# Reordering the head of a fused attention and mixture-of-experts kernel on one NeuronCore: transposed x first on VectorE, zero-fill later, identity multiplications on TensorE

## The chip, the cores and the metric

The kernel runs on one NeuronCore of a Trainium2 chip. The metric is the device time of one execution in microseconds (us), lower is better. Five engines work in parallel and meet at semaphores: TensorE (PE in the rows, with PEld for its weight loads), VectorE (DVE), ScalarE (ACT), GpSimd (POOL) and SyncE (SP), which here issues nearly all DMAs.

## What is computed

The reference is a block over x of shape (8, 128, 128) in f32. Cut to what matters:

```python
def cond(x, type_idx):                    # stage 1, for each of 8 batch entries
    s0, s1, s2 = (relu(x @ share_wi[i]) @ share_wo[i] for i in range(3))
    ea = relu(x @ expert_wi[t]) @ expert_wo[t]            # t = type_idx[b]
    eb = relu(x @ expert_wi[t + 1]) @ expert_wo[t + 1]
    p = softmax(gate_vecs / 0.1)
    e = ea * p[t, t] + eb * p[t, t + 1]
    g = softmax(relu(concat(e, s0, s1, s2)[:, 0] @ gate_w1) @ gate_w2)
    return e * g0 + s0 * g1 + s1 * g2 + s2 * g3

x = x + attention16(cond(x, itok_B_0_2)) @ Wo + bo        # 16 heads of 64
u = adapter_layernorm(x, itok_B_0_8)                      # weights picked per entry
u = u + causal_attention(layernorm(u)) @ c_proj           # 16 heads of 8
u = u + moe_top2(layernorm(u))                            # 8 experts, F = 256
return x + u
```

## The kernel before

The whole block is one program with a stream of instructions written by hand for each engine. Every order of work is fixed in the source; there is no planner. Each stream waits on counted semaphores for the others.

**Stage 1** (the head of the trace) runs fourteen jobs in a fixed list, `jobs`. The batch is split in two groups of four entries (GB = 4). A shared job applies one of the three shared experts to a whole group: four matmuls of 128 by 512 in up() (L486), one for each quarter of the hidden width, four relus, four accumulating matmuls in down() (L504). A picked job applies the two picked experts to one entry: eight matmuls of 128 by 128 in up() (L490), two relus, eight matmuls in down() (L516). The list begins with shared 0, shared 1 and picked 0. TensorE runs up(0), up(1), down(0), up(2), down(1), up(3) and so on. The relus go by turns: those of even number n on ScalarE (L830), those of odd n on VectorE (relu, L998 to L1002); shared job 0 has n = 0 to 3, shared job 1 has 4 to 7, picked job 0 has 8 and 9. The four PSUM banks of the hidden values serve n modulo 4, so matmul n waits for relu n - 4. An f32 matmul leaves two records in the trace, a transpose one.

**The input.** SyncE loads x in two halves (L290, L292), between and behind them the two weight tensors of shared expert 0 (L291, L293), then the indices (L294, L295). It waits for the indices (L296) and goes on with the weights of shared expert 1 (L319, L320) and the picked experts. ScalarE issues three small loads: the type indices for all partitions, the gate vectors and bo (L819 to L821).

**TensorE's head.** Once the identity is there (id_done), TensorE transposes the eight entries of x, each half as soon as it has landed, into banks 6 and 7 (L464). Then up(0) waits for both loads of shared expert 0 and for xT_done, the copy of the transposed half from PSUM to SBUF.

**VectorE's head** (L975 to L996), in this order: wait for the small loads; a cast of the indices (L976), a maximum and a subtraction on the gate vectors (L977, L978), which lets ScalarE take the exponential (L824); the two copies of xT (L981); the rest of the softmax, the one-hot masks and the picked gate weights wab (L983 to L993); then xTw, xT scaled by these weights, in two multiplications of 1024 elements, one for each of the two picked experts, over all eight entries (L996, xTw_done 1 and 2). After these come the relus of the jobs. A picked job's up() waits for xTw_done.

**GpSimd's head** (L384 to L405): the identity, constants, the causal mask, the rank table, then zero-fill of two k tiles of 2048 elements (L397) and of four v tiles of 544 (L399), counted by pad_done, then a wait for the loads of x, Wo and bo and the sum of x and bo (L404). The k tiles are first written by evac_k (L1084, waits for pad_done 2), the v tiles later (L1246, pad_done 6).

**Later stages** overlap by entry: 16-head attention, adapter and layer norms, causal attention with split precision, routing and the mixture of experts. The change does not touch them.

Of the kernel before, what the change touches and what calls it, by code (L numbers as in the profile page):

```python
# [16 lines left out]
ALU = mybir.AluOpType  # L17
# [3 lines left out]
P = 128  # L21
# [9 lines left out]
def build_program(nc, x, itype, ilang, exp_wi, exp_wo, sh_wi, sh_wo, gate_vecs, gate_w1, gate_w2,  # L31
# [11 lines left out]
    GB = 4  # L43
# [3 lines left out]
    with ExitStack() as ctx:  # L47
        def sb(name, shape, dt=F32):
            return ctx.enter_context(nc.sbuf_tensor(name, shape, dt))

        def sem(name):
            return ctx.enter_context(nc.semaphore(name))

        bank = [ctx.enter_context(nc.psum_tensor(f"bank{i}", [P, 512], F32)) for i in range(8)]
# [27 lines left out]
        hid = [hid_all[:, i * 512:(i + 1) * 512] for i in range(8)]  # L82
# [5 lines left out]
        ident = sb("ident", [P, P])  # L88
# [9 lines left out]
        xT = sb("xT", [P, B, P])  # L98
        xTw = sb("xTw", [P, 2, B, P])
# [11 lines left out]
        wab = sb("wab", [P, 2, B])  # L111
# [60 lines left out]
        xT_psum, xT_done, xTw_done = sem("xT_psum"), sem("xT_done"), sem("xTw_done")  # L172
        gv_done, gv_exp = sem("gv_done"), sem("gv_exp")
        up_done, relu_act, relu_dve, down_done = sem("up_done"), sem("relu_act"), sem("relu_dve"), sem("down_done")
# [33 lines left out]
        uses, first_use, job_of = [FC if j[0] == "shared" else 2 for j in jobs], [], []  # L208
# [29 lines left out]
        def at_step(s):  # L238
            return [e if 0 <= e < B else None for e in (s + 1, s, s - 1, s - 2, s - 4, s - 5, s - 6)]

        def hidden_bank(n):
            return bank[n % 4] if n < group_uses else (b_score[1], b_probT[1])[n % 2]
# [4 lines left out]
        def picked_bank(b):  # L247
            return bank[6] if b < GB else b_adapt
# [29 lines left out]
        def relu_sem(n):  # L278
            return relu_act if n % 2 == 0 else relu_dve
# [95 lines left out]
        def _(pool):  # L375
# [17 lines left out]
                            pattern=[[0, HG], [-1, P]], channel_multiplier=1).then_inc(const_done, 1)  # L393
            for e in range(NE):
                g.memset(rank[:, :, e:e + 1], float(NE - e)).then_inc(const_done, 1)
            for s in range(2):
                g.memset(k1[s][:, :, :, :], 0.0).then_inc(pad_done, 1)  # L397
            for s in range(4):
# [31 lines left out]
            for step in range(n_steps):  # L430
                _, n1, _, a, n2, c2, _ = at_step(step)
# [25 lines left out]
        def _(pe):  # L457
            mm = nc.tensor.matmul


            pe.wait_ge(id_done, 1)
            for b in range(B):
                pe.wait_ge(ld_x if b < GB else ld_xb, 16)
                nc.tensor.transpose(bank[6 + b // GB][:, (b % GB) * P:(b % GB + 1) * P], x_all[:, b, :],  # L464
                                    ident[:, :]).then_inc(xT_psum, 1)

            def up(k):
                job = jobs[k]
                if job[0] == "shared":
                    _, grp, i = job  # L470
                    pe.wait_ge(ld_share[i], 32)
                    pe.wait_ge(xT_done, grp + 1)
                else:
                    b = job[1]
                    pe.wait_ge(ld_exp[b % 3], 32 * (b // 3 + 1))
                    pe.wait_ge(xTw_done, 2)
                for j in range(uses[k]):
                    n = first_use[k] + j
                    if n == group_uses:
                        pe.wait_ge(relu_sem(n - 1), n // 2)  # L480
                    elif n == group_uses + 1:
                        pe.wait_ge(shared_out, NS - 1)
                    elif n >= 4:
                        pe.wait_ge(relu_sem(n), (n - (4 if n < group_uses else 2)) // 2 + 1)
                    if job[0] == "shared":
                        last = mm(hidden_bank(n)[:, :], swi[:, i, j * P:(j + 1) * P],  # L486
                                  xT[:, grp * GB:(grp + 1) * GB, :], start=True, stop=True)
                    else:
                        for c in range(FC):
                            last = mm(hidden_bank(n)[:, c * P:(c + 1) * P], ewi[b % 3][:, j, c * P:(c + 1) * P],  # L490
                                      xTw[:, j, b, :], start=True, stop=True)
                    last.then_inc(up_done, 1)

            def down(k):
                job = jobs[k]
                if job[0] == "shared":
                    _, grp, i = job
                    si = grp * NS + i
                    if si >= 2:
                        pe.wait_ge(shared_out, si - 1 if si < NS else si)  # L500
                    for c in range(FC):
                        n = first_use[k] + c
                        pe.wait_ge(relu_sem(n), n // 2 + 1)
                        last = mm(shared_bank(si)[:, :], swo[:, i, c, :], hid[n % 8][:, :],  # L504
                                  start=(c == 0), stop=(c == FC - 1))
                else:
                    b = job[1]
                    if b:
                        pe.wait_ge(expert_out, b)
                    else:  # L510
                        pe.wait_ge(xT_done, 2)
                    for j in range(2):
                        n = first_use[k] + j
                        pe.wait_ge(relu_sem(n), n // 2 + 1)
                        for c in range(FC):
                            last = mm(picked_bank(b)[:, 0:P], ewo[b % 3][:, j, c, :],  # L516
                                      hid[n % 8][:, c * P:(c + 1) * P],
                                      start=(j == 0 and c == 0), stop=(j == 1 and c == FC - 1))
                last.then_inc(down_done, 1)
# [17 lines left out]
            for k in range(group_jobs):  # L537
                up(k)
                if k:
                    down(k - 1)  # L540
            down(group_jobs - 1)
            gate_in(0)
            up(group_jobs)
            gate_out(0)
            up(group_jobs + 1)
            down(group_jobs)

# [269 lines left out]
        def _(act):  # L817
# [14 lines left out]
            def shared_evac(k):  # L832
                _, grp, i = jobs[k]
                act.wait_ge(down_done, k + 1)
                a_(sT[:, i, grp * GB:(grp + 1) * GB, :], shared_bank(grp * NS + i)[:, :],
                   ACT.Copy).then_inc(shared_out, 1)
# [125 lines left out]
        def _(dve):  # L962
            v = nc.vector
# [7 lines left out]
            def bc(ap, n):  # L971
                return ap.unsqueeze(len(ap.shape)).broadcast_to(list(ap.shape) + [n])


            dve.wait_ge(ld_bc, 32)  # L975
            v.tensor_copy(idx_f[:, :], idx_bc[:, :])  # L976
            link(v.tensor_reduce(gvm[:, :], gv[:, :, :], AX.X, ALU.max))  # L977
            v.tensor_tensor(gv[:, :, :], gv[:, :, :], bc(gvm[:, :], E), ALU.subtract).then_inc(gv_done, 1)  # L978
            for half in range(2):
                dve.wait_ge(xT_psum, GB * (half + 1))  # L980
                v.tensor_copy(xT[:, half * GB:(half + 1) * GB, :], bank[6 + half][:, :]).then_inc(xT_done, 1)  # L981
            dve.wait_ge(gv_exp, 1)
            link(v.tensor_reduce(gvm[:, :], gv[:, :, :], AX.X, ALU.add))  # L983
            link(v.reciprocal(gvm[:, :], gvm[:, :]))
# [7 lines left out]
            link(last)  # L992
            link(v.tensor_reduce(wab[:, :, :], wpick[:, :, :, :].rearrange("p j t b -> p j b t"), AX.X, ALU.add))  # L993
            dve.wait_ge(xT_done, 2)
            for j in range(2):
                v.tensor_tensor(xTw[:, j, :, :], xT[:, :, :], bc(wab[:, j, :], P), ALU.mult).then_inc(xTw_done, 1)  # L996

            def relu(n):  # L998
                dve.wait_ge(up_done, n + 1)
                if n >= 8:  # L1000
                    dve.wait_ge(down_done, job_of[n - 8] + 1)
                v.tensor_scalar(hid[n % 8][:, :], hidden_bank(n)[:, :], 0.0, None, ALU.max).then_inc(relu_dve, 1)  # L1002


            def gate_products(grp):
                dve.wait_ge(gate_relu, grp + 1)
# [31 lines left out]
            def relus(k):  # L1038
                for n in range(first_use[k], first_use[k] + uses[k]):
                    if n % 2:  # L1040
                        relu(n)

            def job_out(k):
                if jobs[k][0] == "picked":
                    b = jobs[k][1]
                    dve.wait_ge(down_done, k + 1)
                    v.tensor_copy(eT[:, b, :], picked_bank(b)[:, 0:P]).then_inc(expert_out, 1)

            for k in range(group_jobs):
                relus(k)  # L1050
                if k:
                    job_out(k - 1)
            job_out(group_jobs - 1)
            gate_products(0)
# [236 lines left out]
```

## Time and profile before

| quantity | value |
|---|---|
| device time, median of 3 runs | 370.59 us (369.10 to 371.54) |
| the profiled execution, device time | 369.03 us |
| its span, first to last instruction | 367.1 us |
| mean granted TensorE clock over the span | 0.991 |
| TensorE busy | 331.1 us, 90% of the span |
| VectorE, ScalarE, GpSimd busy | 204.5, 198.0, 116.6 us |

The profile is of one execution. Its span starts at the first instruction; the device time has 1.9 us more around it. All times in rows count from the start of the span. Busy time on an engine that does not end last costs nothing, and a wait counts only where something later waited for it.

### The profile page before, as it was taken

What the parts mean: (1) busy time and instruction counts of PE and PEld (TensorE: products, weight loads), DVE (VectorE), ACT (ScalarE), POOL (GpSimd) and SP (SyncE); (2) the same over time, 40 slices, a digit from 0 to 9 for tenths busy, and PEclk for the clock granted to TensorE, in tenths of its full rate; (3) what the DMA queues carried; (4) which work ended last, traced back from release to release, by engine and by line L of the source; (5) the groups of instructions that cost most, each with busy time, mean ns of one, the idle gap of its engine ahead of it and who ended that gap; (6) DMA issues with size and microseconds to landing.
All of it is one profiled execution on the core that took longest, in us unless ns stands there. A gap on an engine that the chain in (4) does not pass through costs nothing.

```text
span 367.1 us, 7251 instructions
## 1 busy us (share of the span) xinstructions
PE 331.1 (90%) x2372; PEld 253.5 (69%) x2372; DVE 204.5 (56%) x604; ACT 198.0 (54%) x697; POOL 116.6 (32%) x171
## 2 busy tenths in 40 slices
PE   3999999999999879898898998989998889989896
PEld 2456966666797657586586886648677677867796
DVE  3612234624344774857549477686765856663543
ACT  1211123153654545457587586895748569867241
POOL 8000200011222144434645636665235434230100
PEclk9999999999999999999999999999999989999989
DMA  4994670520006011313041131321302132000000
GB/s 127 307 343 122 170 228 3 147 64 0 0 2 229 2 28 56 67 56 68 24 109 27 42 67 27 84 51 46 66 0 75 35 91 35 0 17 0 18 0 16
DMA packets 47657, 26.12 MB, mean 71 GB/s; under 512 B 22788, under 2 KB 44164, under 8 KB 47492
## 3 DMA queue, kind: packets, MB, share of 16 engines
q1 hardware_dynamic: 47188, 25.58, 25.9%
q8 instruction: 20, 0.33, 0.4%
q14 instruction: 17, 0.14, 0.1%
q10 hardware_dynamic: 432, 0.08, 0.1%
HBM read 21.97 MB, written 3.67 MB: 70 GB/s over the span
## 4 chain that ended last, share of the span: by engine, by line
PE 67%; DVE 14%; ACT 9%; issue 6%; DMA 1%; SPq 0%; DVEq 0%; ACTq 0%
PE bank L717 8%; PE bank L582 7%; PE bank L486 6%; PE bank L566 6%; PE bank L504 6%; PE bank L594 5%; PE bank L735 5%; PE bank L618 4%; PE bank L516 4%; PE bank L490 4%; PE bank L569 3%; ACT prob L877 3%; DVE negmax L1068 3%; DVE k L1084 2%; PE bank L609 2%
## 5 line engine op out<-in xcount | busy, mean ns | idle before, releaser
L1068 DVE TENSOR_REDUCE negmax<-bank 128x4 f32<-128x512 f32 x64 | 44.1, 690 | 40.8 <-PE bank L582 24.2
L411 POOL TENSOR_TENSOR prob<-prob,rinv 128x512 f32<-128x512 f32 x32 | 33.3, 1042 | 93.5 <-DVE rinv L1074 93.4
L877 ACT ACTIVATE prob<-bank,negmax 128x128 f32<-128x128 f32 x128 | 45.0, 364 | 25.5 <-DVE negmax L1068 25.5
L886 ACT ACTIVATE probT<-bank 128x512 f32<-128x512 f32 x64 | 37.8, 594 | 4.4 <-PE bank L594 4.2
L582 PE MATMUL bank<-k,q 128*128 128x256 f32 x128 | 34.1, 389 | 2.9 <-ACT prob L877 2.8
L717 PE MATMUL bank<-sT,hid_all 128*128 128x256 f32 x128 | 35.7, 417 | 0.3 <-ACT xTw L905 0.3
L735 PE MATMUL bank<-hid_all,xTw 128*128 128x128 f32 x256 | 35.1, 281 | 0.0
L905 ACT ACTIVATE xTw<-bank 128x512 f32<-128x512 f32 x32 | 19.0, 597 | 29.8 <-PE bank L717 25.7
L735 PEld LDWEIGHTS bank<-hid_all,xTw 128*128 128x128 f32 x256 | 31.9, 192 | 3.6 <-issue 2.4
L1002 DVE TENSOR_SCALAR hid_all<-bank 128x512 f32<-128x512 f32 x20 | 13.8, 692 | 34.2 <-PE bank L486 17.8
L1147 DVE SCALAR_TENSOR_TENSOR sT<-bank,wtok,sT 128x128 f32<-128x128 f32 x64 | 19.4, 345 | 18.8 <-PE bank L735 18.7
L717 PEld LDWEIGHTS bank<-sT,hid_all 128*128 128x128 f32 x128 | 24.4, 208 | 4.8 <-ACT xTw L905 1.7
L582 PEld LDWEIGHTS bank<-k,q 128*128 128x128 f32 x128 | 22.0, 190 | 8.2 <-ACT prob L877 5.0
L411 POOL TENSOR_TENSOR ew<-ew,rinv 128x512 f32<-128x512 f32 x16 | 16.7, 1044 | 31.0 <-DVE rinv L1074 31.0
L877 ACT ACTIVATE ew<-bank,negmax 128x128 f32<-128x128 f32 x64 | 22.7, 373 | 6.9 <-DVE negmax L1068 6.9
L877 ACT ACTIVATION_READ_ACCUMULATOR prob<-bank,negmax 128x1 f32 x128 | 25.9, 203 | 0.0
L877 ACT ACTIVATE sw<-bank,negmax 128x128 f32<-128x128 f32 x64 | 22.7, 379 | 5.1 <-DVE negmax L1068 5.1
L486 PE MATMUL bank<-xT,sw 128*128 128x512 f32 x48 | 24.7, 662 | 0.8 <-ACT hid_all L830 0.7
L830 ACT ACTIVATE hid_all<-bank 128x512 f32<-128x512 f32 x20 | 12.0, 599 | 23.0 <-PE bank L486 13.6
L899 ACT ACTIVATE v<-bank 128x512 f32<-128x512 f32 x16 | 9.6, 598 | 26.4 <-PE bank L569 26.4
L411 POOL TENSOR_TENSOR sw<-sw,rinv 128x512 f32<-128x512 f32 x16 | 16.7, 1044 | 22.0 <-DVE rinv L1074 21.9
L609 PE MATMUL bank<-probT,v 128*64 128x128 f32 x256 | 20.4, 284 | 3.5 <-DVE oT L1092 3.4
(149 smaller groups left out, 676.1 us busy)
## 6 DMA issues: line engine op xcount, KB each, us to landing
ew<-in_L_cond_expert_wi SPq DMA_DIRECT2D x8, 512.0 KB, 3.9
ew<-in_L_cond_expert_wo SPq DMA_DIRECT2D x8, 512.0 KB, 5.2
k_dram<-pieces SPq DMA_DIRECT2D x24, 96.0 KB, 1.7
ew<-q_dram SPq DMA_DIRECT2D x24, 96.0 KB
ew<-k_dram SPq DMA_DIRECT2D x24, 96.0 KB
hid_all<-in_L_ffn_w SPq DMA_DIRECT2D x1, 1024.0 KB, 4.9
sw<-in_L_cond_share_wi SPq DMA_DIRECT2D x3, 256.0 KB, 5.0
sw<-in_L_cond_share_wo SPq DMA_DIRECT2D x3, 256.0 KB, 5.6
```

The costliest lines, as they stand in the source:

```text
L411: g.tensor_tensor(part, part, rinv[t][b % 2][:, heads].unsqueeze(2).broadcast_to([P, HG, P]), ALU.mult).then_inc(norm_done[t], 1)
L486: last = mm(hidden_bank(n)[:, :], swi[:, i, j * P:(j + 1) * P], xT[:, grp * GB:(grp + 1) * GB, :], start=True, stop=True)
L504: last = mm(shared_bank(si)[:, :], swo[:, i, c, :], hid[n % 8][:, :], start=(c == 0), stop=(c == FC - 1))
L566: last = mm(b_proj[:, c * P:(c + 1) * P], w[:, ch * P:(ch + 1) * P], cT[:, b, :], start=True, stop=True)
L582: last = mm(b_score[0][:, c * 256:(c + 1) * 256], q1[b % 2][:, ch, :], k1[b % 2][:, ch, :, :], start=True, stop=True)
L609: last = mm(b_out1[odd * DH1:(odd + 1) * DH1, (ch % 4) * P:(ch % 4 + 1) * P], v1[b % 2][:, head * DH1:(head + 1) * DH1], probT[0][m % 2][: ...
L717: last = mm(hidden_moe(n)[:, c * GM * P:(c + 1) * GM * P], mw1[:, (e * MC + c) * P:(e * MC + c + 1) * P], zT[:, g * GM:(g + 1) * GM, :], s ...
L735: last = mm(moe_bank(k)[:, bb * P:(bb + 1) * P], hM[k % 4][:, (c * GM + bb) * P:(c * GM + bb + 1) * P], mw2[:, e * MC + c, :], start=(c == ...
L877: last = a_(prob[t][b % 2][:, head, :], shown, ACT.Exp, bias=negmax[t][b % 2][:, head:head + 1], accum_out=rowsum[t][b % 2][:, head:head + 1])
L886: a_(probT[t][m % 2][:, :, :], b_probT[t][:, :], ACT.Copy).then_inc(pT_done[t], 1)
L1068: v.tensor_reduce(negmax[t][b % 2][:, g * HG:(g + 1) * HG], shown[:, :].rearrange("p (h k) -> p h k", h=HG), AX.X, ALU.max, negate=True).t ...
L1147: last = v.scalar_tensor_tensor(acc[:, b, :], moe_bank(k)[:, bb * P:(bb + 1) * P], wtok[:, b, e:e + 1], acc[:, b, :], op0=ALU.mult, op1=AL ...
```

## The change

VectorE copies the two halves of xT first, ahead of everything on the gate vectors. relu 1 and relu 3, of shared job 0, come next, ahead of the rest of the softmax and of xTw. xTw is made in four multiplications of 512 elements, the pair for group 0 first, and a picked job of group 0 waits for two of them, one of group 1 for all four. GpSimd waits for all four before it fills k and v with zeros. TensorE multiplies the identity by itself eight times into bank 4, which nothing reads, between id_done and the first transpose.

```diff
@@ gpsimd
             for e in range(NE):
                 g.memset(rank[:, :, e:e + 1], float(NE - e)).then_inc(const_done, 1)
+            pool.wait_ge(xTw_done, 4)
             for s in range(2):
                 g.memset(k1[s][:, :, :, :], 0.0).then_inc(pad_done, 1)
@@ tensor
             pe.wait_ge(id_done, 1)
+            for _ in range(8):
+                mm(bank[4][:, 0:P], ident[:, :], ident[:, :], start=True, stop=True)
             for b in range(B):
                 pe.wait_ge(ld_x if b < GB else ld_xb, 16)
@@ up
-                    pe.wait_ge(xTw_done, 2)
+                    pe.wait_ge(xTw_done, 2 if b < GB else 4)
@@ vector
+            for half in range(2):
+                dve.wait_ge(xT_psum, GB * (half + 1))
+                v.tensor_copy(xT[:, half * GB:(half + 1) * GB, :], bank[6 + half][:, :]).then_inc(xT_done, 1)
             dve.wait_ge(ld_bc, 32)
             v.tensor_copy(idx_f[:, :], idx_bc[:, :])
             link(v.tensor_reduce(gvm[:, :], gv[:, :, :], AX.X, ALU.max))
             v.tensor_tensor(gv[:, :, :], gv[:, :, :], bc(gvm[:, :], E), ALU.subtract).then_inc(gv_done, 1)
-            for half in range(2):
-                dve.wait_ge(xT_psum, GB * (half + 1))
-                v.tensor_copy(xT[:, half * GB:(half + 1) * GB, :], bank[6 + half][:, :]).then_inc(xT_done, 1)
+            def relu(n):
+                dve.wait_ge(up_done, n + 1)
+                if n >= 8:
+                    dve.wait_ge(down_done, job_of[n - 8] + 1)
+                v.tensor_scalar(hid[n % 8][:, :], hidden_bank(n)[:, :], 0.0, None, ALU.max).then_inc(relu_dve, 1)
+
+            relu(1)
+            relu(3)
             dve.wait_ge(gv_exp, 1)
...
             dve.wait_ge(xT_done, 2)
-            for j in range(2):
-                v.tensor_tensor(xTw[:, j, :, :], xT[:, :, :], bc(wab[:, j, :], P), ALU.mult).then_inc(xTw_done, 1)
+            for grp in range(2):
+                part = slice(grp * GB, (grp + 1) * GB)
+                for j in range(2):
+                    v.tensor_tensor(xTw[:, j, part, :], xT[:, part, :], bc(wab[:, j, part], P), ALU.mult).then_inc(xTw_done, 1)
...
             for k in range(group_jobs):
-                relus(k)
                 if k:
+                    relus(k)
                     job_out(k - 1)
```

## Rows read from the trace of the kernel before

**Rows 1.** The page: busy time by engine, and the chain that ended last.

```profile
PE 331.1 (90%) x2372; PEld 253.5 (69%) x2372; DVE 204.5 (56%) x604; ACT 198.0 (54%) x697; POOL 116.6 (32%) x171
...
PE 67%; DVE 14%; ACT 9%; issue 6%; DMA 1%; SPq 0%; DVEq 0%; ACTq 0%
```

**Rows 2.** Windows in the head: length, busy us (records) by engine, granted clock, DMA share, GB/s.

```profile
core 0: us, PE busy (x) PEld busy (x) DVE busy (x) ACT busy (x) POOL busy (x), PEclk, DMA share, GB/s
...
8.49:13.30 4.81, 4.80 (x6) 2.14 (x7) 4.60 (x16) 0.60 (x1) 0.51 (x2) 1.00 0.85 237
13.30:18.00 4.70, 4.70 (x12) 1.98 (x11) 2.25 (x4) 1.79 (x3) 0.00 (x0) 1.00 1.08 340
```

**Rows 3.** Timeline of the head: start, duration, engine, line, operation, count, idle before.

```profile
1.18 0.29 POOL L385 TENSOR_SCALAR_AFFINE_SELECT ident<-ident 128x128 f32<-128x128 f32 x1 [0.25 <-POOL ident L384]
...
2.26 0.51 SPq L293 DMA_DIRECT2D sw<-in_L_cond_share_wo  x1
...
3.48 3.55 POOL L397 MEMSET k<- 128x2048 f32 x2
...
5.59 1.08 PE L464 MATMUL bank<-ident,x_all 128*128 128x128 f32 x4 [5.59 <-DMA x_all<-in_x]
5.65 1.89 DVE L976 CAST idx_f<-idx_bc 128x8 f32<-128x8 int32 x1 [5.65 <-DMA gv<-in_L_cond_gate_vecs]
...
6.96 2.04 POOL L399 MEMSET v<- 128x544 f32 x4
...
7.31 1.11 PE L464 MATMUL bank<-ident,x_all 128*128 128x128 f32 x4 [0.63 <-DMA x_all<-in_x]
...
7.67 1.49 DVE L981 COPY xT<-bank 128x512 f32<-128x512 f32 x2
...
8.43 0.43 SPq L320 DMA_DIRECT2D sw<-in_L_cond_share_wo  x1
8.46 0.50 PEld L486 LDWEIGHTS bank<-xT,sw 128*128 128x128 f32 x2 [0.44 <-DMA sw<-in_L_cond_share_wo]
...
11.20 2.36 DVE L996 TENSOR_TENSOR xTw<-xT,wab 128x1024 f32<-128x1024 f32 x2
...
14.69 0.69 DVE L1002 TENSOR_SCALAR hid_all<-bank 128x512 f32<-128x512 f32 x1 [0.53 <-PE bank L486]
```

**Rows 4.** Line 486 in two short windows: ns min/median/max, first and last start.

```profile
L486 PE MATMUL bank<-xT,sw x2: 1057/1057/1057, 9.5 to 10.3; 128*128 128x512 f32 x2
...
L486 PE MATMUL bank<-xT,sw x3: 592/592/593, 13.6 to 14.5; 128*128 128x512 f32 x3
```

**Rows 5.** DMA issues at 2.26 and at 8.43: size, us from issue to landing.

```profile
sw<-in_L_cond_share_wo SPq DMA_DIRECT2D x1, 256.0 KB, 5.8
...
sw<-in_L_cond_share_wo SPq DMA_DIRECT2D x1, 256.0 KB, 3.0
```

**Rows 6.** Groups of VectorE by line and shape, head: busy us, mean ns.

```profile
L1002 DVE TENSOR_SCALAR hid_all<-bank 128x512 f32<-128x512 f32 x4 | 2.8, 690 | 2.6 <-PE bank L486 2.6
...
L981 DVE COPY xT<-bank 128x512 f32<-128x512 f32 x2 | 1.4, 688 | 0.1
...
L978 DVE TENSOR_TENSOR gv<-gv,gvm 128x12 f32<-128x12 f32 x1 | 0.2, 172 | 0.0
```

**Rows 7.** Timeline around the first picked job.

```profile
20.93 0.19 PEld L490 LDWEIGHTS bank<-xTw,ew 128*128 128x128 f32 x1 [0.24 <-issue]
...
21.36 1.75 PEld L490 LDWEIGHTS bank<-xTw,ew 128*128 128x128 f32 x15 [0.24 <-issue]
```

**Rows 8.** Line 404, the next operation of GpSimd.

```profile
L404 POOL TENSOR_TENSOR x_all<-x_all,bo_bc x1: 2371/2371/2371, 39.3 to 39.3; 128x1024 f32<-128x1024 f32 x1
```

**Rows 9.** The chain in order of time: start, us, what.

```profile
57.55 0.89 PE bank L566 x8
```

**Rows 10.** Windows near the end, columns as in rows 2.

```profile
344.60:348.00 3.40, 1.74 (x14) 1.35 (x13) 2.29 (x9) 0.00 (x0) 0.97 (x2) 1.00 0.15 41
348.00:349.00 1.00, 1.00 (x4) 0.91 (x5) 0.61 (x4) 0.08 (x1) 0.00 (x0) 0.51 0.04 8
...
351.00:352.00 1.00, 1.00 (x8) 0.88 (x6) 0.74 (x5) 0.30 (x2) 0.00 (x0) 0.79 0.00 0
352.00:353.00 1.00, 1.00 (x9) 0.95 (x8) 0.26 (x1) 0.35 (x1) 0.00 (x0) 1.00 0.00 0
```

More of the change, by code:

```diff
@@ L994, in _ @@
             dve.wait_ge(xT_done, 2)
-            for j in range(2):
-                v.tensor_tensor(xTw[:, j, :, :], xT[:, :, :], bc(wab[:, j, :], P), ALU.mult).then_inc(xTw_done, 1)
[L998 to L1002, printed above, removed]
+            for grp in range(2):
+                part = slice(grp * GB, (grp + 1) * GB)
+                for j in range(2):
+                    v.tensor_tensor(xTw[:, j, part, :], xT[:, part, :], bc(wab[:, j, part], P), ALU.mult).then_inc(xTw_done, 1)
             def gate_products(grp):
```

## The prediction

> **What bounds the kernel now.** I read the page's busy shares and its chain first: TensorE is busy for 90% of the span and carries 67% of the chain that ended last [rows 1]. The timeline of the head comes next: TensorE does nothing until 5.59 us, then four transposes, then from 7.31 four more, and L486 begins behind them [rows 3]; from 8.49 it is full [rows 2]. So this change can act in two ways: by moving the 8.49, or by making the matmuls behind it faster. After that only a new wait could matter.
>
> The pace behind 8.49 is the more interesting part. In the two windows on either side of 13.30 the same stream makes six records in 4.81 us, then twelve in 4.70 [rows 2]. Two records of L486 start 0.8 us apart and last 1057 ns at first, later 0.45 apart and 592 ns, for one shape [rows 4]. That is half pace, the 1.2 GHz level, and then the 2.4 GHz level. The column of granted clock says 1.00 in both windows [rows 2], so in the head I go by the pace and not by that column. I put the change at 13.3. TensorE had then been busy without a gap for 4.8 us; before that it had only the transposes. At full clock the 4.8 us would have taken 2.4: **that is all that the clock can give back in the head**.
>
> Why 8.49? The first up() needs three things: all eight transposes, since they stand ahead of it in TensorE's order; the first copy of xT; and both loads of shared expert 0. The second of these lands at 2.26 + 5.8 = 8.06 [rows 3, 5]. The last transpose starts near 8.0 (four in 1.11 us from 7.31, the last with 0.4 of its own length), so the next matmul could start at 8.2. The first copy of xT ran from 7.67 to about 8.36 (two copies in 1.49, 0.69 each [rows 3, 6]) and comes last. It could have run at 6.7, but VectorE was until 7.54 inside a cast of 8 elements that took 1.89 us, while GpSimd was writing zeros to k and v [rows 3]. An operation of 12 elements takes 0.17 us right after [rows 6].
>
> **The change, part by part.**
>
> 1. xT's copies first. The first goes to 6.7 to 7.4, the second to 8.45 to 9.15, behind its transposes. What is late next is TensorE's own row of transposes (8.2) and the load at 8.06. Gain: 8.49 to 8.2, 0.3 us. Bounds: 0 (should the load be the true last: the trace puts the 0.44 us of idle ahead of that weight load down to it [rows 3]) and 0.43 (8.06, should the transposes run at the full clock).
>
> 2. Zero-fill behind the scaled x. 3.55 and 2.04 us of GpSimd [rows 3] move from 3.5 to about 20 us. They issue no DMA. Behind them in its order stands the sum of x and bo at L404, which started only at 39.3, behind a load [rows 8]; 20.3 + 5.6 = 26 is ahead of that. The first reader, the copy of k, comes after the projection matmuls that start at 57.55 [rows 9]. Cost nothing. While the fill runs, VectorE does relu from PSUM; the two copies of xT, from PSUM too, ran beside fills at 688 ns, relu without any at 690 [rows 6], so I charge nothing; the upper bound is one operation held for as long as the cast was, 1.7 us. The Trainium skill (SBUF — State Buffer, Who interferes with whom) says that a VectorE copy or cast in a two-port mode and a GpSimd operation lock each other out, and that an operation with no second SBUF read is left alone; the cast of 1.89 us agrees with the first and the copies of 0.69 with the second. Without the second half of that rule the relus would be held, up to the 1.7 us above.
>
> 3. Softmax of the gate vectors behind the copies. Its first three operations take some 0.5 us from 9.15, so ScalarE's exponential comes near 9.7, before relu 0, which waits for a first matmul that ends between 9.1 (full clock from 8.2) and 10.2 (half). At the full clock relu 0 is up to 0.8 us late by it; its bank is wanted again by the fifth matmul, 3.4 us after the first at the earliest, 11.6. Cost nothing; if the stall of 1.7 us came back there, relu 0 would end at 12.2, and the loss would be 0.6 with the clock up and nothing with it down.
>
> 4. relu 1 and relu 3 ahead of the scaled x. relu 1 gets earlier, relu 3 stays where it was, at 14.69 to 15.4 [rows 3]. Then come the small operations, which ran from 9.16, the end of the copies, to 11.20 [rows 3], 2.0 us: 17.4. Then four multiplications of 512 elements. No row has this form; the nearest are 1.18 us at 1024 elements (two in 2.36 [rows 3]) and 0.17 at 12 [rows 6], which by a straight line gives 0.68; bounds 0.59 (half of the large one) and 1.18 (no shorter at all). I take 0.68: the pair for the first four entries is done at 18.8, all at 20.1. TensorE wants the pair at 20.93, and relu 5, now behind the multiplications at 20.1 to 20.8, for the second half of L490, 21.36 + 0.89 = 22.25 [rows 7]. Margins 2.1 and 1.4 us, so nothing is paid. With a faster clock both sides shift alike, since relu 3 is tied to TensorE. At the bound of 1.18 a multiplication all is done at 22.1, relu 5 at 22.8, and TensorE stands 0.6 us. So part 4 lies between 0 and 0.6; I take 0.
>
> 5. The multiplications of the identity. The identity is ready at 1.18 + 0.29 = 1.47 [rows 3]. Eight f32 multiplications are sixteen records, as the eight of L490 are, in some 1.75 us at the full clock [rows 7]; at half of it 3.5 plus 0.2 of tail. From 1.5 to 5.2: it ends before x arrives at 5.59, so its own cost is nothing. At 0.27 us a record (a transpose with its tail, 1.08 for four [rows 3]) it would reach 5.9 and push the first transposes by 0.3, which the gap of 0.63 ahead of the second half absorbs [rows 3]. Its gain is what it does to the clock: between 0 (the rise comes when it came before) and 2.4 us (the clock is up from 8.2 on). A loss is the third rival. The difficulty is the stretch between 5.2 and 8.2, where TensorE has two groups of four transposes and gaps, just ahead of the matmuls that are to profit. The nearest row for that is at the other end of the trace: after a stretch from 344.60 to 348.00 with 1.74 us of busy time in 3.40, the granted clock is 0.51, still 0.79 on average from 351, and 1.00 from 352 [rows 10]. That speaks for little. I take a quarter, 0.6 us, as what a median of several executions sees, some of which gain and some not.
>
> The Trainium skill (TensorE: Matmul & The Clock Gate, Part 1) says that the slow level is the default and that activity releases it; by that rule alone the burst would pay the whole 2.4. The same page (Part 4) says that transposes do not bring the full clock, and by that the two groups would be no bridge and the 2.4 would go to nearly 0. The trace agrees with the second as far as it goes: the eight transposes were followed by half pace.
>
> Sum against the profiled execution, 369.03 us (span 367.1 and 1.9 around it): 0.3 + 0.6 = 0.9, 368.1. The median of the runs shown is 370.59, 1.56 above that execution, and the same step from it gives **369.7**.
>
> **Rivals.**
> - The clock stays up (0.25). The burst and the transposes together hold it, and the matmuls of shared job 0 run at 0.43 us a record from 8.2. 0.3 + 2.4 = 2.7: 367.9. For it: eight transposes are work too. Against it: the fall at 348 [rows 10]. Shared expert 1 is then wanted at 8.2 + 3.4 = 11.6 and lands at 8.43 + 3.0 = 11.4 [rows 3, 5]; just in time.
> - The change does not do what it says (0.17): the load and the transposes hold the first up(), and the burst leaves no trace in the clock. 0 to 0.2: 370.5. For it: the row that names the load [rows 3].
> - Slower (0.12): the burst raises the clock early, and the sparse stretch 5.2 to 8.2 lets it fall again just as the ups begin, so that the half pace lasts beyond 13.3. At 348 such a fall cost some 3.4 us at half clock, 1.7 us [rows 10]; of it 0.3 comes back by part 1: 370.6 + 1.4 = 372.0. It decides once the rise comes later than 13.9 with the first matmul at 8.2. Against it: the execution shown already had 4.8 us at half pace.
>
> A second source of scatter: the fall at 348 may be gone, or come elsewhere, when everything is shifted by a microsecond; 1.7 us either way.
>
> **How the numbers follow.** Forecast 0.46 with its own range 368.9 to 370.3; rivals 0.25, 0.17, 0.12. The range takes in the first rival and most of the last: 367.5 to 371.6. About 1% (3.7 us) is what a measurement of this kernel can tell from no change. Faster by over 1% needs the first rival and the fall at 348 gone together, 2.7 + 1.7 = 4.4: 0.08. Slower by over 1% needs the last rival, part 4's bound and a further fall, 1.4 + 0.6 + 1.7 = 3.7: 0.03. The rest, 0.89, is within 1%.
>
> **What would show it.** Right: the first copy of xT starts near 6.7; sixteen records on TensorE from 1.5 to some 5.2; the first record of L486 at 8.1 to 8.3; no idle time of TensorE before L490; the fills at about 20. The pace of L486 tells the clock: 0.85 us apart until 13 or so, the burst did nothing; 0.43 from the start, the first rival; 0.43 and then 0.85, the last. Wrong: a first record of L486 at 8.46 or later (the load was the last); L490 waiting for xTw or relu 5 (part 4 mis-sized); transposes later than 5.9.

## The result, and the profile after

| | median | runs | range |
|---|---|---|---|
| before | 369.96 us | 22 | 368.14 to 374.38 |
| after | 367.72 us | 22 | 363.74 to 369.58 |

The ratio is 0.993, 95% interval 0.9911 to 0.995: 1.8 to 3.3 us off, 2.2 by the medians. The ratio leaves out the slow runs, the five of the changed kernel above 369.2 and the one of the kernel before at 374.38, so the 2.2 of all runs is the more cautious figure. The forecast was a step of 0.9. The profiled execution of the changed kernel took 369.58 us, the longest of its 22: its clock fell in four places, as shown below, so it is read for its order and not for its length.

The head of the changed kernel, from the timeline (start, duration, engine, line, operation):

```profile
1.53 3.52 PE L464 MATMUL bank<-ident 128*128 128x128 f32 x16 [1.53 <-POOL ident L385]
...
5.39 0.66 PE L467 MATMUL bank<-ident,x_all 128*128 128x128 f32 x4 [0.34 <-DMA x_all<-in_x]
6.08 0.69 DVE L980 COPY xT<-bank 128x512 f32<-128x512 f32 x1 [6.08 <-PE bank L467]
...
7.22 0.66 PE L467 MATMUL bank<-ident,x_all 128*128 128x128 f32 x4 [1.17 <-DMA x_all<-in_x]
...
7.95 0.43 PEld L489 LDWEIGHTS bank<-xT,sw 128*128 128x128 f32 x2 [0.32 <-DMA sw<-in_L_cond_share_wo]
7.95 8.83 PE L489 MATMUL bank<-xT,sw 128*128 128x512 f32 x16
...
8.52 0.16 DVE L982 CAST idx_f<-idx_bc 128x8 f32<-128x8 int32 x1
...
16.13 2.50 DVE L1010 TENSOR_TENSOR xTw<-xT,wab 128x512 f32<-128x512 f32 x4
...
18.55 1.28 DVE L989 TENSOR_SCALAR hid_all<-bank 128x512 f32<-128x512 f32 x2
18.69 3.55 POOL L398 MEMSET k<- 128x2048 f32 x2 [15.13 <-DVE xTw L1010]
...
19.62 0.19 PEld L493 LDWEIGHTS bank<-xTw,ew 128*128 128x128 f32 x1 [0.24 <-issue]
```

Read against [rows 3]: the sixteen records of the burst end at 5.05, before x is there. The transposes that follow take 0.66 us for four instead of 1.08 and 1.11, so the clock had risen before them, during the burst. The first copy of xT starts at 6.08, the first record of the shared job (L486 before, L489 now) at 7.95 instead of 8.49, and what it waits for is the load of shared expert 0. The cast takes 0.16 us, not 1.89. The four multiplications took 2.50, 0.62 us each, near the 0.68 assumed; the pair that the first picked job needs is ready after half of them, at 17.4, and TensorE comes for it at 19.62, with no wait.

The windows of the same execution (columns as in rows 2) show what the clock did:

```profile
7.00:8.00 1.00, 0.70 (x5) 0.47 (x5) 0.09 (x1) 0.00 (x0) 0.00 (x0) 1.00 0.10 26
8.00:9.00 1.00, 1.00 (x2) 0.48 (x3) 0.92 (x4) 0.02 (x1) 0.00 (x0) 0.53 0.17 35
...
11.00:12.00 1.00, 1.00 (x3) 0.30 (x2) 0.33 (x1) 0.00 (x0) 0.00 (x0) 0.77 0.75 240
12.00:13.00 1.00, 1.00 (x4) 0.47 (x3) 0.36 (x1) 0.47 (x1) 0.00 (x0) 1.00 1.04 358
248.00:249.00 1.00, 1.00 (x7) 1.00 (x6) 0.00 (x0) 0.01 (x1) 0.10 (x1) 0.50 0.00 0
326.00:327.00 1.00, 1.00 (x4) 0.82 (x3) 0.86 (x6) 0.02 (x1) 0.25 (x1) 0.50 0.00 0
350.00:351.00 1.00, 0.91 (x3) 0.19 (x1) 0.83 (x5) 0.99 (x2) 0.00 (x0) 0.50 0.00 0
```

At 8.0, right when the ups begin, the granted clock falls to 0.5, and it is back before 12. That is the mechanism of the third rival, in this one execution, but not its outcome: it asked for half pace beyond 13.3. Three more falls come near 247, 325 and 349. Over the 22 runs the mean granted clock goes with the time: two runs at 1.0 took 363.74 and 363.87, one at 0.991 took 365.95, most at 0.986 took 367.3 to 369.3, those at 0.981 took 369.3 to 369.6. So the length of one execution cannot weigh a microsecond. That left two questions: what gave the 2.2, and what the burst does on average.

### The profile page after: what moved, and what is told of

It reads as the page before. It is cut to its first block, busy times and chain, and to the rows that moved or that the text cites. A ratio compares the mean times of both kernels' runs of the same rounds, so it can differ in the third digit from the quotient of the medians.

```text
span 367.6 us, 7268 instructions
## 1 busy us (share of the span) xinstructions
PE 333.4 (91%) x2372; PEld 257.2 (70%) x2388; DVE 203.5 (55%) x606; ACT 197.9 (54%) x697; POOL 116.6 (32%) x171
## 4 chain that ended last, share of the span: by engine, by line
PE 66%; DVE 14%; ACT 10%; issue 7%; DMA 2%; SPq 0%; DVEq 0%; ACTq 0%
PE bank L720 7%; PE bank L585 7%; PE bank L489 6%; PE bank L569 6%; PE bank L507 6%; PE bank L597 5%; PE bank L738 5%; PE bank L621 5%; PE bank L519 4%; PE bank L493 4%; PE bank L572 3%; ACT prob L880 3%; DVE negmax L1075 3%; DVE k L1091 2%; PE bank L612 2%
## 5 line engine op out<-in xcount | busy, mean ns | idle before, releaser
L720 PE MATMUL bank<-sT,hid_all 128*128 128x256 f32 x128 | 34.8, 410 | 0.3 <-ACT xTw L908 0.3
L489 PE MATMUL bank<-xT,sw 128*128 128x512 f32 x48 | 24.0, 644 | 0.8 <-ACT hid_all L833 0.7
L1091 DVE COPY k<-bank 64x512 f32<-64x512 f32 x32 | 21.9, 684 | 2.6 <-PE bank L569 1.4
```

The source lines that it names most:

```text
L720: last = mm(hidden_moe(n)[:, c * GM * P:(c + 1) * GM * P], mw1[:, (e * MC + c) * P:(e * MC + c + 1) * P], zT[:, g * GM:(g + 1) * GM, :], s ...
L1091: last = v.tensor_copy(k1[b % 2][rows, 4 * half:4 * half + 4, odd, :], b_proj[rows, :].rearrange("p (c k) -> p c k", c=4))
```

## The experiments

All ratios are to the kernel before, timed on the same chip in the same batch. Each batch ran on a chip of its own, so times of two batches are compared with care.

**First batch: the parts apart.** The theory was that the burst's effect on the clock gives most of it; the rival, that the reordering does. First the changed kernel without the burst:

```diff
             pe.wait_ge(id_done, 1)
-            for _ in range(8):
-                mm(bank[4][:, 0:P], ident[:, :], ident[:, :], start=True, stop=True)
```

> The changed kernel without the eight identity multiplications; reordering and late zero-fill stay. Theory C (the burst's effect on the clock is most of the gain of 2.2 us): 0.2 to 0.6 us below the kernel before, ratio 0.998 to 1.000; first record of the first shared job at 8.0 to 8.3, its records 0.85 us apart until some 11.5 to 15. Theory R (the reordering is most of the gain): 1.5 to 2.2 us below, ratio 0.994 to 0.996.

Measured: 368.25 us against 370.24, ratio 0.9944 (0.9926 to 0.9963). Rival R's number. Then the burst alone, put into the kernel before:

```diff
             pe.wait_ge(id_done, 1)
+            for _ in range(8):
+                mm(bank[4][:, 0:P], ident[:, :], ident[:, :], start=True, stop=True)
```

> The kernel before with the eight identity multiplications alone; VectorE's and GpSimd's order as before. Theory C: 1.4 to 2.0 us below the kernel before, ratio 0.995 to 0.996; the transposes run at the full clock (four in 0.66 us instead of 1.1), but the first copy of xT still starts behind the cast at 7.5 to 7.7, so the first shared record stays at 8.4 or later. Theory R: within 0.4 us of the kernel before.

Measured: 370.45, ratio 0.9988 (0.996 to 1.0016): nothing that can be told. The interval only just reaches the 0.996 of theory C, and the run without the burst is well outside of C's range: theory C fell. Its timeline holds the reason for both results:

```profile
3.48 3.55 POOL L397 MEMSET k<- 128x2048 f32 x2
...
5.63 3.37 DVE L978 CAST idx_f<-idx_bc 128x8 f32<-128x8 int32 x1 [5.63 <-DMA gv<-in_L_cond_gate_vecs]
...
6.96 2.02 POOL L399 MEMSET v<- 128x544 f32 x4
...
9.14 1.28 DVE L983 COPY xT<-bank 128x512 f32<-128x512 f32 x2
...
9.96 6.41 PE L488 MATMUL bank<-xT,sw 128*128 128x512 f32 x11 [2.01 <-DVE xT L983]
```

Here the cast is held for 3.37 us, until 9.0, which is the end of the last fill (6.96 + 2.02), not until 7.54 as in [rows 3]. The copy of xT starts at 9.14 and TensorE stands for 2.01 us until 9.96. In the execution on which the prediction was built the cast got free 1.5 us sooner, between two of the fills.

The third kernel of the batch put five more identity multiplications between the two groups of transposes:

```diff
             for b in range(B):
+                if b == GB:
+                    for _ in range(5):
+                        mm(bank[4][:, 0:P], ident[:, :], ident[:, :], start=True, stop=True)
                 pe.wait_ge(ld_x if b < GB else ld_xb, 16)
```

> The changed kernel with five more identity multiplications between the two groups of transposes, where TensorE stood idle from 6.05 to 7.22 in the profile. Theory C, with the fall of the clock at 8.0 put down to the sparse stretch from 5.1 to 7.9: the fall becomes rare, and the time is 0.4 to 1.5 us below the changed kernel, ratio to before 0.989 to 0.993. Theory R, and also C if that stretch has nothing to do with the fall: as the changed kernel, 0.993 to 0.995.

Measured: 366.68, ratio 0.9899 (0.9876 to 0.9922), theory C's range for this one. Its windows from 7 to 10 us stay at 1.00, and the pace agrees: three and four records in the windows from 8 and from 9, where the changed kernel has two in the window from 8, and the sixteen records of L492 take 7.13 us instead of 8.83:

```profile
7.00:8.00 1.00, 1.00 (x10) 0.91 (x9) 0.07 (x1) 0.00 (x0) 0.00 (x0) 1.00 0.05 12
8.00:9.00 1.00, 1.00 (x3) 0.41 (x3) 0.93 (x4) 0.00 (x0) 0.00 (x0) 1.00 0.18 61
9.00:10.00 1.00, 1.00 (x4) 0.39 (x3) 0.24 (x1) 0.70 (x2) 0.00 (x0) 1.00 1.00 283
```

The fourth took the late fill back out of the changed kernel:

```diff
-            pool.wait_ge(xTw_done, 4)
             for s in range(2):
                 g.memset(k1[s][:, :, :, :], 0.0).then_inc(pad_done, 1)
```

> The changed kernel with the zero-fill of k and v back at 3.5 us (no wait for the scaled x). If the fills only ever held the cast, and that cast now comes behind the copies of xT: as the changed kernel, ratio 0.993 to 0.995, copies of xT at 6.1 and 7.9 of 0.69 us each, the cast held until about 9.0. If the fills also hold the copies: first copy over 1 us long, ratio 0.996 or more.

Measured: 366.75, ratio 0.99 (0.9864 to 0.9936), a little below the range that was told, and not told apart from the changed kernel.

```profile
6.69 0.69 DVE L979 COPY xT<-bank 128x512 f32<-128x512 f32 x1 [6.69 <-PE bank L466]
...
8.29 7.13 PE L488 MATMUL bank<-xT,sw 128*128 128x512 f32 x16
```

Both copies of xT, from 6.69 and from 8.25, ran beside the fills at 0.69 us each; the cast came behind them at 8.86, when the last fill was ending, and took 0.16. With the copies first, the fills may stay where they were.

This kernel has no bridge, and its median is within 0.1 us of the kernel with the bridge in the same batch; in its profiled execution the ups ran at full pace from the start all the same. So the medians of this batch do not show what the bridge is worth.

**Second batch: which part of the reordering.** Theory H came from the 3.37 us above.

```diff
+            pool.wait_ge(xTw_done, 2)
             for s in range(2):
                 g.memset(k1[s][:, :, :, :], 0.0).then_inc(pad_done, 1)
```

> The kernel before with one edit: the zero-fill of k and v waits for the scaled x. Theory H (the first cast on VectorE was held by the fills, until 7.5 us in the execution shown and until 9.0 in others, and the first copy of xT behind it; that hold is most of the gain): the cast takes 0.2 us, the first copy starts at 6.4 to 6.8, the first shared record at 7.9 to 8.3, and the time is 1.4 to 2.1 us below the kernel before, ratio 0.994 to 0.996. Rival O (the order of the relus, the split of the scaled x and the copies ahead of everything carry the gain): within 0.5 us of the kernel before.

Measured: 369.0 against 371.13, ratio 0.9948 (0.9918 to 0.9977). The cast is back at the size of its neighbours, and TensorE starts at 8.11 with no idle time put down to xT:

```profile
5.53 0.17 DVE L977 CAST idx_f<-idx_bc 128x8 f32<-128x8 int32 x1 [5.53 <-DMA gv<-in_L_cond_gate_vecs]
...
6.59 0.69 DVE L982 COPY xT<-bank 128x512 f32<-128x512 f32 x1 [0.62 <-PE bank L465]
...
8.11 5.43 PE L487 MATMUL bank<-xT,sw 128*128 128x512 f32 x10
...
14.12 2.84 PE L487 MATMUL bank<-xT,sw 128*128 128x512 f32 x6 [0.57 <-DVE hid_all L1003]
```

The other single edit moves the two copies of xT ahead of the wait for the small loads, as in the change, and nothing else:

```diff
+            for half in range(2):
+                dve.wait_ge(xT_psum, GB * (half + 1))
+                v.tensor_copy(xT[:, half * GB:(half + 1) * GB, :], bank[6 + half][:, :]).then_inc(xT_done, 1)
             dve.wait_ge(ld_bc, 32)
```

> The kernel before with one edit: the two copies of xT stand first on VectorE; fills, relus and the scaled x as before. Theory H: first copy at 6.4 to 6.8 of 0.69 us beside the fills, ratio 0.994 to 0.996, as with the late fill alone. Rival O: half of the gain or less, ratio 0.997 or more.

Measured: 368.7, ratio 0.9934 (0.9897 to 0.9972).

```profile
6.40 0.69 DVE L977 COPY xT<-bank 128x512 f32<-128x512 f32 x1 [6.40 <-PE bank L464]
...
7.90 5.79 PE L486 MATMUL bank<-xT,sw 128*128 128x512 f32 x10
...
14.66 2.84 PE L486 MATMUL bank<-xT,sw 128*128 128x512 f32 x6 [0.97 <-DVE hid_all L1002]
```

Each edit alone gives, as far as the times can tell, what both give together with the early relus and the split of the scaled x (0.9944). Rival O is out. But the early relus are not idle: in both single edits TensorE stood once, for 0.57 and for 0.97 us, until VectorE had done relu 1 behind the two long multiplications of the scaled x. In the kernels with the early relus this wait is gone. A wait that the earlier start brings about, and that the early relus take away again, is less than these intervals can resolve.

The changed kernel once more, in this batch:

> The changed kernel once more, for another look at its head and for a comparison on the same chip. Theory C' (the burst of eight raises the clock at 4.5 to 8.0 depending on the execution, and pays only where it does not fall again before the first shared job): ratio 0.992 to 0.995, 0.3 to 1.0 us below the kernels of this batch with one edit. Rival N (the burst pays nothing): the same ratio as theirs within 0.001.

Measured: 368.24, ratio 0.9906 (0.9868 to 0.9944); 0.8 and 0.5 us below the two single edits, with overlapping intervals, and the early relus are part of that difference too. In this execution the burst ended at 5.3 and the transposes still took 1.09 and 1.12 us, half pace, and the ups ran at half pace to about 11. The burst pays in some executions only.

The late falls of the clock blur all of this, so the last kernel of the batch, the one with the bridge, also fills idle stretches of TensorE late in the program:

```diff
+            def warm(n):
+                for _ in range(n):
+                    mm(b_probT[1][:, 0:P], ident[:, :], ident[:, :], start=True, stop=True)
...
+                if step == 9:
+                    warm(3)
                 if a is not None:
                     y_transpose(a)
...
+                warm({9: 2, 11: 4, 13: 5}.get(step, 0))
                 if r is not None:
                     z_transpose(r)
...
                 if r is not None and r % GM == GM - 1:
+                    warm(1 if step >= 9 else 0)
                     router(r // GM)
```

> The changed kernel with five identity multiplications between the two groups of transposes, and in steps 9, 11 and 13 one to five more in idle stretches of TensorE ahead of a transpose or of the router, into a bank that is free there. If the late falls of the granted clock (three spells of 3.4 us in the profile of the changed kernel, near 247, 325 and 349) come from sparse stretches, at most one is left, the mean granted clock is 0.995 or more, and the time is 3.5 to 6 us below the kernel before, ratio 0.984 to 0.990. If they come from something else: as with the five alone, ratio 0.990.

Measured: 364.44 (364.28 to 365.81), ratio 0.9818 (0.9764 to 0.9871), 6.7 us below the kernel before and below even the expected range; five of six runs lie within 0.3 us. On its page the clock row has no gap:

```profile
PEclk9999999999999999999999999999999999999999
```

**Third batch: the burst without the blur.** With the late multiplications in place and no bridge, once with and once without the burst of eight (the edits are those above, taken out of the last kernel):

> The changed kernel (burst of eight, nothing between the transposes) with the late identity multiplications of steps 9, 11 and 13, which keep the late stages at a granted clock of 1.0, so that the head alone makes the difference. Theory C' (the burst pays only where the clock does not fall again before the first shared job): two groups of times, 364.2 to 364.8 us where it holds and 365.5 to 366.3 where it fell; median 0 to 1.5 us above the kernel with the bridge (364.44), and 0.5 to 1.5 us below the kernel of this batch without any burst. Rival N (the burst pays nothing): as that kernel.

> The same without the burst of eight: reordering and late multiplications alone. The clock rises in every execution only some time after the first shared record at 7.9 (between 10.2 and 14 us in the looks so far), half of that time is lost: 365.4 to 367.4 us, median near 366.3. Rival N: the same as the kernel with the burst, within 0.3 us.

Measured on one chip, six runs each: 365.41 (364.31 to 366.04) with the burst, 366.45 (365.63 to 367.25) without. The ranges overlap a little, and so do the intervals of the two ratios, 0.9876 (0.9843 to 0.991) and 0.9904 (0.9871 to 0.9937). The late falls were not quite gone: two runs without the burst and one with it have a mean granted clock of 0.995, and the medians of the others are 0.9 apart. So the burst is worth about 1.0 us, half of the 2.0 that separates 366.45 from the 364.44 of the kernel with the bridge. This last kernel is from the batch before, on a chip whose kernel before was not faster (371.13 against 370.19). The two groups of times did not come as told: one run is at 364.31, five lie between 365.3 and 366.0.

**Two more profiled executions of the kernel before.**

> The kernel before, one more look at its head. Theory H: the cast on VectorE is held until 7.5 or until 9.0 us, with the first shared record at 8.5 or 9.9; the second is expected more often than the first, since the median of the runs lies 1.2 to 2.0 us above the execution shown first. Against it: the cast ends at 7.5 again and the time is 370 or more.

```profile
5.31 3.69 DVE L976 CAST idx_f<-idx_bc 128x8 f32<-128x8 int32 x1 [5.31 <-DMA gv<-in_L_cond_gate_vecs]
...
6.95 2.02 POOL L399 MEMSET v<- 128x544 f32 x4
...
9.13 1.28 DVE L981 COPY xT<-bank 128x512 f32<-128x512 f32 x2
...
9.96 4.60 PE L486 MATMUL bank<-xT,sw 128*128 128x512 f32 x5 [1.82 <-DVE xT L981]
```

The chain of waits of this execution, in order of time (start, us, what), runs through the cast:

```profile
1.19 4.09 DMA gv<-in_L_cond_gate_vecs
5.28 0.02 issue
5.31 3.69 DVE idx_f L976
...
9.21 0.61 DVE xT L981
```

> The kernel before, another look at its head. Theory H: the cast is held until 7.5 or until 9.0 us, more often the second; against it: the cast ends at 7.5 again and the time is 370 or more.

The second is the same: cast from 5.33 to 9.0, first record at 9.95. The times were 370.53 and 370.41. Of four profiled executions with the old order on VectorE and the early fill (the first, these two and the kernel with the burst alone), three had the cast held to the end of the fills.

**One number for the head.** From the first record of the first down() on, TensorE works at the same spacing in every trace for at least 15 us, so the start of this record weighs the head alone, without the late falls:

```profile
17.92 3.60 PE L504 MATMUL bank<-hid_all,sw 128*128 128x512 f32 x8
19.60 3.60 PE L504 MATMUL bank<-hid_all,sw 128*128 128x512 f32 x8
16.62 3.60 PE L507 MATMUL bank<-hid_all,sw 128*128 128x512 f32 x8
14.71 3.60 PE L510 MATMUL bank<-hid_all,sw 128*128 128x512 f32 x8
```

These are the first execution before, the next one before, the changed kernel and the kernel with the bridge. All of them:

| order in the head | start of down(), us |
|---|---|
| before, cast free in the middle of the fills | 17.92 |
| before, cast held to their end | 19.60, 19.35 |
| the same with the burst | 18.36 |
| late fill alone; early copies alone | 16.80; 17.34 |
| whole reordering, no burst | 16.81, 16.42 |
| whole reordering, burst | 16.62, 16.16, 16.12, and 15.26 with the early fill |
| whole reordering, burst and bridge | 14.71, 14.97 |

A held cast moves this start by 1.4 to 1.7 us, and the two held executions took 1.5 and 1.4 us longer than the first one at the same mean granted clock of 0.991: the hold goes through to the end.

## Why the prediction was wrong

The direction was right and the size was not: 0.9 us forecast, 2.2 measured. By its own steps:

- **Part 1, the step that failed.** It priced the earlier copy of xT at 8.49 less 8.2, 0.3 us, from one execution. The 8.49 belonged to a lucky one; the usual first record is at 9.96 and goes to 7.9 to 8.1, some 1.9 us. The single edits measured 1.9 and 2.4 by their ratios. The mechanism, a copy behind a cast that the fills hold, was the right one; the length of the hold was mis-sized. The two things that the text had were enough to ask the question: the fills last until 9.0 [rows 3], while the cast came free at 7.54 in the middle of them; and the median lay 1.56 above the profiled execution, which the sum carried along as an offset instead of asking what was longer in the median run. The difference of the first records, 1.47, is nearly that offset.
- The transposes and the load of shared expert 0 as what is late next: right, 7.95 with that load as the releaser in the changed kernel, and 7.90 to 8.11 right behind the transposes where these ran at half pace. The 0 and 0.43 bounds of part 1 were both bounds of the lucky case.
- **Part 2.** Cost nothing: right. Its bound of 1.7 us for a held operation was too low, since an operation was held 3.69. What it missed is that part 2 is itself a cure for the hold, as good as part 1. On the Trainium skill (SBUF — State Buffer, Who interferes with whom): casts of 0.16 to 0.17 us with GpSimd silent, 3.4 to 3.7 with the fills, and copies from PSUM at 0.69 either way agree with it. The prediction's second half of that rule is the page's only for operations outside the two-port modes; the cast, too, has no second input.
- **Parts 3 and 4.** Nothing lost, as forecast: the exponential ran at 8.98. The pair of the scaled x had a margin of 2.2 us (17.4 to 19.62) where 2.1 was told, relu 5 one of 1.7 (done at 18.55 + 0.69 = 19.24, wanted at 20.05 + 0.89 = 20.94) where 1.4 was told. What the prediction did not say is that the early relus take away a wait that the earlier start brings about (0.57 and 0.97 us in the single edits); the times do not resolve it, and nothing shows a gain of the split.
- **Part 5.** The burst's own cost nothing: right, 1.53 to 5.05. Its worth, 0.6, was a guessed quarter and came near by luck: about 1.0 with the late falls mostly out of the way. In the change as made it is not resolved: by the ratios, the two measurements of the changed kernel are 0.5 and 1.4 us beyond the kernel without the burst, on other chips. Of the first rival's 2.4, some 2.0 came with the bridge; without it, one of four profiled executions with the burst and the early copies had full pace from the first up. That the measured 367.7 is this rival's 367.9 is chance: most of the 2.2 was there without the burst (0.9944). The third rival's mechanism occurred in the profiled execution, where the clock was back by 11.5, and down() still began at 16.62, no later than the 16.81 of the kernel without the burst. On the Trainium skill (TensorE: Matmul & The Clock Gate, Part 1 and Part 4): neither rule alone gives the 1.0, and runs show both ends, ups at full pace from 7.74 in the kernel with the bridge and at half pace to about 11 in the second profile of the changed kernel.
- The late fall at 348 as a second source of scatter: right in kind, and larger than told. The trace before had a second one near 294, which the prediction did not look for. Removing them was worth about as much as the whole reordering: from 366.68 to 364.44, 2.2 us by the medians and 3.0 by the ratios, across two batches on two chips.

How long the cast is held is seen in four profiled executions only. The times of the other runs fit a hold that is mostly the long one: of 20 runs of the kernel before in the three batches with a mean granted clock of 0.991, 18 took 370.1 to 370.7, where both held executions lie, and two took 368.85 and 369.03, where the first one lies. That these two had the short hold is not shown.

## What to carry to other kernels

When a tiny VectorE operation takes microseconds, look at what GpSimd does beside it, and take the end of all of GpSimd's back-to-back work as the end of the hold, not the end seen once. When the median lies above the profiled execution by more than the effect that is being priced, find out what differs before the sum is made, from a second profiled execution. Where the clock falls late, compare the start of a fixed instruction behind the changed stretch as well as the whole time. Idle stretches of TensorE ahead of dense matmuls can be filled with multiplications that nobody reads; here that brought more than it cost, right ahead of the dense work and in the late sparse stages, and not only at the start.

## What the runs showed of the hardware that was not expected

A waiting VectorE cast was passed over by several GpSimd fills in a row: in the execution with the cast from 5.31 to 9.00, four fills began from 6.95 on, and none let the cast in; in the first profile it got in at about 7.5, behind the first of these four. In the changed kernels that start at full clock, the load of shared expert 1 becomes the next limit: in the kernel with all multiplications the fifth matmul's weights wait for it.

```profile
11.44 0.30 PEld L492 LDWEIGHTS bank<-xT,sw 128*128 128x128 f32 x2 [0.77 <-DMA sw<-in_L_cond_share_wo]
```

That is the 11.4 of the prediction's first rival. TensorE itself lost less than these 0.77 us: its sixteen records took 7.17 us, from 7.80 to the first record of down() at 14.97, against 16 times 0.43, or 6.88. So a reordering of the loads could go for some 0.3 us. It was not tried.
